# Masking local-attention scores on VectorE and subtracting the row maximum on GpSimd

## The chip, the cores and the metric

The kernel runs on one core of a Trainium2 chip. The metric is the device time of one execution in microseconds (us); lower is better. The engines have short names in the profile: PE is TensorE's matmul, PEld its weight load, DVE is VectorE, ACT is ScalarE, POOL is GpSimd and SP is SyncE, whose queue issues the DMAs.

## The reference

A first small attention (16 heads of width 8, softmax over the heads of one token) is followed by six layers of windowed attention with a feed-forward part, over 2 x 1024 tokens of width 128. All data are float32. Only the windowed attention of a layer matters here. Cut to that:

```python
# per layer: 16 heads of width 64, windows of 32 tokens; each window sees itself and the window before it
mask = (it < jb) | (it > jb + w) | (jb == -1)        # future, too far back, before the first token
sim = jnp.einsum('bhwie,bhwje->bhwij', bq, bk2) * QK_SCALE      # QK_SCALE = 8
sim = jnp.where(mask, -jnp.finfo(sim.dtype).max, sim)
attn = jax.nn.softmax(sim, -1)                       # over 64 keys
out = jnp.einsum('bhwij,bhwje->bhwie', attn, bv2)
```

So each query row has 64 scores per head, some of them masked, and the softmax subtracts the maximum of the row before the exponential.

## The kernel before, in words

There are three parts: `first_attention`, `layers` (the six layers, nearly all of the time) and `finish`. `layers` works on tiles of 128 tokens, 16 per layer, 96 in all, numbered n. Four tiles make a group of 512 tokens, which is the unit of the output projection and of the feed-forward part; there are 24 groups.

PSUM is one ring of four slots, each 128 x 1024 float32 (`ring`). PE works through one list written ahead, `ORDER`. It is made of steps i; a step takes, for different tiles, `q`, `PT`, `k`, `qT`, `W`, `O`, `kT`, `mean`, `y`, `v`, `var`, `S`, `h` in this order (`STEP`), each delayed by so many steps (`LATE`): `q` and `k` of tile i are projected in step i, the transposes `qT` and `kT`, the values `v` and the scores `S` of a tile come one step after its projection, and `PT` (the transpose of the probabilities) and `O` (their product with the values) three steps after it. The parts of a group come once in four steps: `W` in one step, `mean` and `var` in the next, `h` in the third (after `S`), `y` in the fourth. So the four steps of a group differ in length: below, the W step, the mean step, the h step and the y step are named by what PE does in them. A unit of PE's work waits until its slot of the ring was drained by whoever read the last result in it.

The path of one tile's scores, in the kernel before:

- PE, `S` (L956 to L973): eight bf16 matmuls of 512 columns write the mask into the slot (L962; `identb` picks the row of `mask`, four windows by two halves), then it waits for the copies of `qT` and `kT` and adds 64 products of q and k (L970; the trace has two records for each float32 matmul, so 128).
- DVE, `soft` (L842): negated row maximum `nm` from PSUM (L844), then the scores plus `nm` from PSUM to `prob` in SBUF (L849), which drains the slot.
- ACT, `exponentials` (L752, L754): waits for that drain, then exp of `prob` in place.
- DVE, `sums` (L852): row sums (L856) and reciprocals (L858).
- POOL, `normalise` (L683, L685): `prob` times the reciprocal, in place.
- PE, `PT` (L978), ACT copies it (L710), PE `O` (L988).

Every engine takes its instructions in the order of its own loop over i. What stands beside the scores in these loops:

```python
# POOL
each(lambda n: join(0, n), tile_at(i, "q"))      # L674: the two rotary halves of q added (join), then of k
each(lambda n: join(1, n), tile_at(i, "k"))
each(normalise, tile_at(i - 1, "S"))             # L685
each(lambda n: scale(0, n), tile_at(i, "q"))     # L680: q, then k, divided by its length
each(lambda n: scale(1, n), tile_at(i, "k"))
```

ACT's step is: square of q, copy of PT, square of k, copy of qT, exponentials, copy of O (L710), copy of kT (L739, and L743 for the first 32 columns of the next tile), ffn_square (L769) and ffn_rstd (L773, L775), copy of v, rsqrt (L723, L725), gelus. DVE's step is: rotation of q and of k (L826, L829), sums, centre, lengths (L837, L840), add_attention, add_ffn, affine (L877, L880), soft, gates (L887). `rsqrt` waits for L840, and `scale` waits for `rsqrt`. At the end of each layer POOL also makes the rotary tables of the next one (`tables`, L663 and L667).

Of the kernel before, what the change touches and what calls it, by code (L numbers as in the profile page):

```python
# [13 lines left out]
BF16 = mybir.dt.bfloat16  # L14
# [5 lines left out]
P = 128  # L20
B, N, D = 2, 1024, 128
T = B * N
GT = 512
# [60 lines left out]
def first_attention(nc, c, x, wqkv, wproj, bproj, weights):  # L84


    with ExitStack() as ctx:
# [16 lines left out]
        cleared, cast_ready, wT_filled, wT_ready = sem("p_cleared"), sem("cast_ready"), sem("wT_filled"), sem("wT_ready")  # L104
# [49 lines left out]
        with nc.Block() as block:  # L154
# [79 lines left out]
            def _(act):  # L234
                act.dma_start(c.ident[:], c.ident_dram).then_inc(w_loaded, 16)
                act.dma_start(win[:], wqkv.rearrange("(a p) m -> p a m", p=P)).then_inc(w_loaded, 16)
                act.dma_start(c.mask32[:], c.mask_dram).then_inc(w_loaded, 16)
# [73 lines left out]
            def _(dve):  # L311
# [55 lines left out]
                dve.wait_ge(w_loaded, 80)  # L367
                nc.vector.tensor_copy(c.identb[:], c.ident[:]).then_inc(cast_ready, 1)
                nc.vector.tensor_copy(c.mask[:], c.mask32[:]).then_inc(cast_ready, 1)
# [13 lines left out]
                dve.wait_ge(cast_ready, 2)  # L383
# [181 lines left out]
def layers(nc, c, wt):  # L565
# [4 lines left out]
    with ExitStack() as ctx:  # L570
# [10 lines left out]
        nm, rs = sb("nmax_l", [P, 2, 2, NC]), sb("rsum", [P, 2, NC, 2])  # L581
# [3 lines left out]
        gl, hh = sb("gelu", [P, 2, GT]), sb("hidden", [P, len(FCH), GT])  # L585
        kT_cleared, v_cleared = sem("kT_cleared"), sem("v_cleared")
# [32 lines left out]
        with nc.Block() as block:  # L619
# [35 lines left out]
            def _(pool):  # L655
# [26 lines left out]

                def normalise(n):  # L683
# [13 lines left out]
                for i in range(TILES + 3):  # L697
                    each(lambda n: join(0, n), tile_at(i, "q"))
# [8 lines left out]
            def _(act):  # L707
# [44 lines left out]
                def exponentials(n):  # L752
                    act.wait_ge(*read("S", n))
                    nc.scalar.activation(prob[:, n % 2], prob[:, n % 2], ACT.Exp, scale=8.0 * SS_SCALE).then_inc(exp_ready, 1)  # L754
# [56 lines left out]
            def _(dve):  # L811
# [30 lines left out]
                def soft(n):  # L842
                    dve.wait_ge(filled["S"], n + 1)
                    nc.vector.tensor_reduce(nm[:, n % 2], by_rc(unit("S", n)), AX.X, ALU.max, negate=True).then_inc(nm_ready, 1)  # L844
                    dve.wait_ge(nm_ready, n + 1)
                    if n >= 2:
# [3 lines left out]
                                            nm[:, n % 2, :, :, None].broadcast_to([P, 2, NC, 2 * WIN]), ALU.add).then_inc(drained[slot("S", n)], 1)  # L850
# [69 lines left out]
            def _(pe):  # L920
# [7 lines left out]
                for kind, n in ORDER:  # L928
# [27 lines left out]
                    elif kind == "S":  # L956
                        first_tile = int(n % QT == 0)
                        for j in range(WPT):
                            rows = first_tile if j == 0 else 0
                            for r in range(2):  # L960
                                half = slice(64 * r, 64 * r + 64)
                                nc.tensor.matmul(ps[32 * j:32 * j + 32, r * GT:(r + 1) * GT], c.identb[half, 64 * r:64 * r + WIN],  # L962
# [203 lines left out]
```

## Time and profile before

| | |
|---|---|
| median of 3 runs | 1831.44 us (1829.8 to 1835.4) |
| the profiled execution's own time | 1833.4 us |
| its span, first to last instruction | 1831.6 us |
| mean granted clock of TensorE | 0.967 of full speed |
| PE busy | 1689.8 us, 92% of the span |
| DVE, ACT, POOL busy | 1377.3, 1041.1 and 1134.5 us (75%, 57%, 62%) |
| layers, starts of the first and the last score matmul | 203.6 to 1759.3 us |

An engine's busy time counts its instructions from start to end; overlapping matmuls are counted once. The profile says of idle time which engine or DMA ended it; "issue" is idle time for which the profile shows no awaited instruction. A share over the whole span mixes steps of different kinds, so the rows further below are mostly from the order of time in single steps.

### The profile page before, as it was taken

What the parts mean: (1) busy time and instruction counts of PE and PEld (TensorE: products, weight loads), DVE (VectorE), ACT (ScalarE), POOL (GpSimd) and SP (SyncE); (2) the same over time, 40 slices, a digit from 0 to 9 for tenths busy, and PEclk for the clock granted to TensorE, in tenths of its full rate; (3) what the DMA queues carried; (4) which work ended last, traced back from release to release, by engine and by line L of the source; (5) the groups of instructions that cost most, each with busy time, mean ns of one, the idle gap of its engine ahead of it and who ended that gap; (6) DMA issues with size and microseconds to landing.
All of it is one profiled execution on the core that took longest, in us unless ns stands there. A gap on an engine that the chain in (4) does not pass through costs nothing. (4 is left out here: it accounts for less than half of the span.)

```text
span 1831.6 us, 67475 instructions
## 1 busy us (share of the span) xinstructions
PE 1689.8 (92%) x30124; PEld 1045.9 (57%) x30124; DVE 1377.3 (75%) x1486; ACT 1041.1 (57%) x1357; POOL 1134.5 (62%) x578
## 2 busy tenths in 40 slices
PE   6774899999999998999999999999999999999986
PEld 4551465656555665666656565565656665666552
DVE  2972897787777877778868778778787887887832
ACT  2223565567556556556657656566756765665643
POOL 4763987565656666567656667656675665665611
PEclk9996899999999999999999999999999999999988
DMA  5000122122222112221213222213221221221210
GB/s 149 1 1 0 38 71 54 37 54 85 66 54 54 48 44 89 65 52 50 55 49 88 65 56 54 54 37 90 66 65 37 55 54 48 65 70 40 54 37 23
DMA packets 75892, 99.55 MB, mean 54 GB/s; under 512 B 22486, under 2 KB 35540, under 8 KB 75476
## 3 DMA queue, kind: packets, MB, share of 16 engines
q1 hardware_dynamic: 74916, 94.91, 19.0%
q8 instruction: 238, 3.90, 0.9%
q14 instruction: 50, 0.41, 0.1%
q10 hardware_dynamic: 688, 0.33, 0.1%
HBM read 18.64 MB, written 1.05 MB: 11 GB/s over the span
## 5 line engine op out<-in xcount | busy, mean ns | idle before, releaser
L674 POOL TENSOR_TENSOR rot<-rot 128x1024 f32<-128x1024 f32 x192 | 453.1, 2371 | 279.9 <-DVE rot L829 279.8
L680 POOL TENSOR_TENSOR rot<-rot,rsqrt 128x1024 f32<-128x1024 f32 x192 | 363.8, 1916 | 262.1 <-ACT rsqrt L725 262.1
L941 PE MATMUL ring<-w_qkv,xsA 128*128 128x512 f32 x768 | 373.2, 610 | 4.5 <-PEq L154 4.5
L716 ACT ACTIVATE squares<-ring 128x1024 f32<-128x1024 f32 x192 | 197.1, 1027 | 195.9 <-PE ring L941 195.5
L826 DVE TENSOR_TENSOR rot<-ring,rope_layer 128x1024 f32<-128x1024 f32 x192 | 234.7, 1222 | 90.2 <-ACT squares L716 77.6
L829 DVE TENSOR_TENSOR rot<-ring,rope_layer 128x1024 f32<-128x1024 f32 x192 | 233.0, 1214 | 0.0
L844 DVE TENSOR_REDUCE nmax_l<-ring 128x16 f32<-128x1024 f32 x96 | 117.2, 1220 | 154.0 <-PE ring L970 154.0
L837 DVE TENSOR_REDUCE ss<-squares 128x16 f32<-128x1024 f32 x192 | 220.4, 1189 | 0.2 <-issue 0.2
L955 PE MATMUL ring<-ident,rot 128*128 128x128 f32 x1536 | 208.6, 280 | 12.7 <-POOL rot L680 7.2
L988 PEld LDWEIGHTS ring<-pT,v_win 64*64 64x64 f32 x9216 | 194.2, 138 | 45.1 <-issue 45.1
L988 PE MATMUL ring<-pT,v_win 64*64 64x32 f32 x9216 | 206.2, 223 | 13.2 <-issue 13.2
L955 PEld LDWEIGHTS ring<-ident,rot 128*128 128x128 f32 x1536 | 175.2, 143 | 68.7 <-issue 56.4
L710 ACT ACTIVATE oT_grp<-ring 128x1024 f32<-128x1024 f32 x96 | 98.4, 1026 | 183.7 <-PE ring L988 183.6
L941 PEld LDWEIGHTS ring<-w_qkv,xsA 128*128 128x128 f32 x768 | 134.0, 192 | 120.0 <-issue 113.4
L988 PE MATMUL ring<-pT,v_tok 64*64 64x32 f32 x3072 | 192.9, 222 | 2.5 <-issue 2.5
L685 POOL TENSOR_TENSOR l_prob<-l_prob,rsum 128x1024 f32<-128x1024 f32 x96 | 182.9, 1905 | 12.5 <-DVE rsum L858 12.5
L949 PE MATMUL ring<-w_qkv,xsA 128*128 128x512 f32 x384 | 182.4, 597 | 0.3 <-ACT qT L710 0.3
L970 PE MATMUL ring<-kT,qT 64*32 64x64 f32 x12288 | 145.1, 224 | 31.8 <-issue 31.8
L995 PE MATMUL ring<-oT_grp,w_o 128*128 128x512 f32 x384 | 168.8, 592 | 0.0
L988 PEld LDWEIGHTS ring<-pT,v_tok 64*64 64x64 f32 x3072 | 164.3, 138 | 2.1 <-issue 2.1
L970 PEld LDWEIGHTS ring<-kT,qT 64*32 64x32 f32 x12288 | 140.4, 105 | 40.1 <-issue 35.1
L710 ACT ACTIVATE v_tok<-ring 128x1024 f32<-128x1024 f32 x96 | 98.0, 1021 | 91.8 <-PE ring L949 91.5
(122 smaller groups left out, 2429.5 us busy)
## 6 DMA issues: line engine op xcount, KB each, us to landing
v_win<-v_tok SPq DMA_DIRECT2D x384, 128.0 KB, 2.4
v_win<-v_tok SPq DMA_DIRECT2D x384, 64.0 KB, 2.1
w_qkv<-in_L_ffn_Wqkv SPq DMA_DIRECT2D x18, 512.0 KB, 6.5
w_o<-in_L_ffn_Wo SPq DMA_DIRECT2D x24, 128.0 KB, 3.4
w<-in_L_ffn_W SPq DMA_DIRECT2D x6, 341.0 KB
xin<-in_L_attn_x SPq DMA_DIRECT2D x4, 256.0 KB, 4.6
rope<-in_rope SPq DMA_DIRECT2D x1, 1024.0 KB, 7.1
out<-e_rows SPq DMA_DIRECT2D x4, 256.0 KB, 2.3
```

Source lines behind the costliest of these rows:

```text
L674: nc.gpsimd.tensor_tensor(rot[:, x, n % 2, :], rot[:, x, n % 2, :], rot2[:, x, :], ALU.add).then_inc(rot_ready[x], 1)
L680: nc.gpsimd.tensor_tensor(hv, hv, yv[:, x * HEADS:(x + 1) * HEADS, None].broadcast_to([P, HEADS, DH]), ALU.mult).then_inc(unit_ready[x], 1)
L685: nc.gpsimd.tensor_tensor(prob[:, n % 2], prob[:, n % 2], rs[:, n % 2, :, :, None].broadcast_to([P, NC, 2, 2 * WIN]), ALU.mult).then_inc(p ...
L710: nc.scalar.activation(out, unit(kind, n) if in_ is None else in_, ACT.Copy).then_inc(drained[slot(kind, n)], 1)
L716: nc.scalar.activation(sqr[:, x, :], unit("qk"[x], n), ACT.Square).then_inc(sq_ready[x], 1)
L826: nc.vector.tensor_tensor(heads(rot[:, x, n % 2, :]), heads(unit(kind, n)), table(0), ALU.mult).then_inc(t1_ready[x], 1)
L829: nc.vector.tensor_tensor(heads(rot2[:, x, :]), heads(unit(kind, n))[:, :, ::-1, :], table(1), ALU.mult).then_inc(drained[slot(kind, n)], 1)
L837: nc.vector.tensor_reduce(ss[:, x * HEADS:(x + 1) * HEADS], sqr[:, x, :].rearrange("p (h d) -> p h d", h=HEADS), AX.X, ALU.add).then_inc(s ...
L941: m = nc.tensor.matmul(ps[:, h * GT:(h + 1) * GT], c.xsA[:, tile_col(n):tile_col(n) + P], wt.qkv[:, layer % 2, f:f + GT], start=True, stop ...
L955: m = nc.tensor.transpose(ps[:, ch * P:(ch + 1) * P], rot[:, x, n % 2, ch * P:(ch + 1) * P], c.ident[:])
L970: m = nc.tensor.matmul(ps[32 * j:32 * j + 32, r * GT + ch * 64:r * GT + ch * 64 + 64], qT[64 * r:64 * r + 64, ch, 32 * j:32 * j + 32], kT[ ...
L988: m = nc.tensor.matmul(ps[64 * a:64 * a + 64, col:col + 32], window(n, j, r)[:, ch + a, :], pT[64 * r:64 * r + 64, ch + a, 32 * j:32 * j + ...
```

## The change

The mask is no longer written by PE. DVE adds it to the scores while it moves them from PSUM to `prob` (which drains the slot), then takes the negated maximum from `prob` in SBUF. The maximum is subtracted by POOL, in place, in a new function `subtract_max`, which stands first in POOL's step. The exponential waits for that. The mask stays in float32 (the bf16 copies of identity and mask, and the two casts that made them, are gone), and its second variant, for the first tile of a sequence, now has the rule for the first window in its rows 0 to 31 alone. The score matmuls start their own sums (`start=True`).

```diff
@@ layers: buffers
-        nm, rs = sb("nmax_l", [P, 2, 2, NC]), sb("rsum", [P, 2, NC, 2])
+        nm, rs = sb("nmax_l", [P, 2, NC, 2]), sb("rsum", [P, 2, NC, 2])
+        centred_ready = sem("scores_centred")
@@ layers: GpSimd
+                def subtract_max(n):
+                    pool.wait_ge(nm_ready, n + 1)
+                    nc.gpsimd.tensor_tensor(prob[:, n % 2], prob[:, n % 2], nm[:, n % 2, :, :, None].broadcast_to([P, NC, 2, 2 * WIN]),
+                                            ALU.add).then_inc(centred_ready, 1)
...
                 for i in range(TILES + 3):
+                    each(subtract_max, tile_at(i - 1, "S"))
                     each(lambda n: join(0, n), tile_at(i, "q"))
@@ layers: ScalarE
                 def exponentials(n):
-                    act.wait_ge(*read("S", n))
+                    act.wait_ge(centred_ready, n + 1)
@@ layers: VectorE
                 def soft(n):
                     dve.wait_ge(filled["S"], n + 1)
-                    nc.vector.tensor_reduce(nm[:, n % 2], by_rc(unit("S", n)), AX.X, ALU.max, negate=True).then_inc(nm_ready, 1)
-                    dve.wait_ge(nm_ready, n + 1)
                     if n >= 2:
                         dve.wait_ge(filled["PT"], n - 1)
                         dve.wait_ge(rs_ready, n - 1)
                     nc.vector.tensor_tensor(prob[:, n % 2].rearrange("p c r k -> p r c k"), by_rc(unit("S", n)),
-                                            nm[:, n % 2, :, :, None].broadcast_to([P, 2, NC, 2 * WIN]), ALU.add).then_inc(drained[slot("S", n)], 1)
+                                            c.mask[:, int(n % QT == 0), None, None, :].broadcast_to([P, 2, NC, 2 * WIN]),
+                                            ALU.add).then_inc(drained[slot("S", n)], 1)
+                    dve.wait_ge(*read("S", n))
+                    nc.vector.tensor_reduce(nm[:, n % 2], prob[:, n % 2], AX.X, ALU.max, negate=True).then_inc(nm_ready, 1)
@@ layers: TensorE, kind S
-                        first_tile = int(n % QT == 0)
-                        for j in range(WPT):
-                            rows = first_tile if j == 0 else 0
-                            for r in range(2):
-                                half = slice(64 * r, 64 * r + 64)
-                                nc.tensor.matmul(ps[32 * j:32 * j + 32, r * GT:(r + 1) * GT], c.identb[half, 64 * r:64 * r + WIN],
-                                                 c.mask[half, rows, None, :].broadcast_to([64, NC, 2 * WIN]),
-                                                 start=True, stop=False, skip_group_check=True)
...
-                                        start=False, stop=(ch == NC - 1), skip_group_check=True)
+                                        start=True, stop=True)
@@ first_attention: VectorE
-                dve.wait_ge(w_loaded, 80)
-                nc.vector.tensor_copy(c.identb[:], c.ident[:]).then_inc(cast_ready, 1)
-                nc.vector.tensor_copy(c.mask[:], c.mask32[:]).then_inc(cast_ready, 1)
...
-                dve.wait_ge(cast_ready, 2)
@@ constants
-    start = np.where(j < 0, f(NEG), ordinary)
+    start = np.where((np.arange(P)[:, None] < WIN) & (j < 0), f(NEG), ordinary)
```

## Rows read from the trace of the kernel before

**Rows 1.** The page, busy time: engine, us (share of the span), instructions.

```profile
PE 1689.8 (92%) x30124; PEld 1045.9 (57%) x30124; DVE 1377.3 (75%) x1486; ACT 1041.1 (57%) x1357; POOL 1134.5 (62%) x578
```

**Rows 2.** A stretch: length, PE, PEld, DVE, ACT, POOL busy, granted clock, DMA.

```profile
500.00:800.00 300.00, 288.01 (x5428) 179.45 (x5426) 237.02 (x248) 183.62 (x232) 190.30 (x96) 0.98 0.22 59
```

**Rows 3.** Order of time after a W step's scores (start us, us): PE, ACT, POOL.

```profile
1019.58 0.41 PE L962 MATMUL ring<-mask,identb 64*32 64x512 bf16 x8
1019.80 1.46 PE L970 MATMUL ring<-kT,qT 64*32 64x64 f32 x128
...
1027.66 1.05 ACT L754 ACTIVATE l_prob<-l_prob 128x1024 f32<-128x1024 f32 x1
...
1021.25 3.77 POOL L680 TENSOR_TENSOR rot<-rot,rsqrt 128x1024 f32<-128x1024 f32 x2 [6.26 <-ACT rsqrt L725]
```

**Rows 4.** L970 in slices of 0.1 us: PE busy (count), PEld busy (count).

```profile
1019.70:1019.80 0.10, 0.00 (x0) 0.05 (x8) 1.00 0.00 0
1019.80:1019.90 0.10, 0.10 (x16) 0.09 (x13) 1.00 0.00 0
```

**Rows 5.** Instructions by line: count | busy us, mean ns | idle before.

```profile
L674 POOL TENSOR_TENSOR rot<-rot 128x1024 f32<-128x1024 f32 x192 | 453.1, 2371 | 279.9 <-DVE rot L829 279.8
...
L685 POOL TENSOR_TENSOR l_prob<-l_prob,rsum 128x1024 f32<-128x1024 f32 x96 | 182.9, 1905 | 12.5 <-DVE rsum L858 12.5
...
L849 DVE TENSOR_TENSOR l_prob<-ring,nmax_l 128x1024 f32<-128x1024 f32 x96 | 117.5, 1224 | 3.3
L844 DVE TENSOR_REDUCE nmax_l<-ring 128x16 f32<-128x1024 f32 x96 | 117.2, 1220 | 154.0 <-PE ring L970 154.0
L856 DVE TENSOR_REDUCE rsum<-l_prob 128x16 f32<-128x1024 f32 x96 | 116.0, 1209 | 3.8 <-ACT l_prob L754 3.8
...
L962 PE MATMUL ring<-mask,identb 64*32 64x512 bf16 x768 | 39.4, 387 | 0.1
```

**Rows 6.** A mean step's scores to an h step's, in order of time, four engines.

```profile
633.66 0.41 PE L962 MATMUL ring<-mask,identb 64*32 64x512 bf16 x8
...
645.40 0.41 PE L962 MATMUL ring<-mask,identb 64*32 64x512 bf16 x8
...
635.16 0.69 DVE L877 TENSOR_TENSOR f_xn<-f_xn,f_sd 128x512 f32<-128x512 f32 x1 [0.86 <-ACT f_sd L775]
...
636.49 3.77 POOL L680 TENSOR_TENSOR rot<-rot,rsqrt 128x1024 f32<-128x1024 f32 x2 [2.32 <-ACT rsqrt L725]
641.23 4.71 POOL L674 TENSOR_TENSOR rot<-rot 128x1024 f32<-128x1024 f32 x2 [0.97 <-DVE rot L829]
...
641.74 1.05 ACT L754 ACTIVATE l_prob<-l_prob 128x1024 f32<-128x1024 f32 x1
642.79 1.03 ACT L710 ACTIVATE oT_grp<-ring 128x1024 f32<-128x1024 f32 x1
...
644.77 0.38 ACT L743 ACTIVATE kT<-ring 128x256 f32<-128x256 f32 x1
```

**Rows 7.** The first steps of the layers, before group work, three engines.

```profile
217.76 3.77 POOL L680 TENSOR_TENSOR rot<-rot,rsqrt 128x1024 f32<-128x1024 f32 x2 [0.64 <-ACT rsqrt L725]
...
226.62 1.90 POOL L685 TENSOR_TENSOR l_prob<-l_prob,rsum 128x1024 f32<-128x1024 f32 x1
...
227.72 0.84 DVE L840 TENSOR_SCALAR ss<-ss 128x32 f32<-128x32 f32 x1
...
264.12 1.46 PE L970 MATMUL ring<-kT,qT 64*32 64x64 f32 x128
```

**Rows 8.** Waits of PE in the layers: us in total, times, longest.

```profile
PE ring L970 <- issue: 31.8, 21, 2.4
```

**Rows 9.** DVE at a layer's end, where POOL had no idle time.

```profile
565.12 2.45 DVE L877 TENSOR_TENSOR f_xn<-f_xn,f_sd 128x512 f32<-128x512 f32 x1
```

**Rows 10.** The last two steps with scores: POOL and ACT.

```profile
1746.56 3.77 POOL L680 TENSOR_TENSOR rot<-rot,rsqrt 128x1024 f32<-128x1024 f32 x2 [6.28 <-ACT rsqrt L725]
...
1750.69 1.05 ACT L754 ACTIVATE l_prob<-l_prob 128x1024 f32<-128x1024 f32 x1
```

More of the change, by code:

```diff
@@ L103, in first_attention @@
         x_loaded, w_loaded, const_loaded = sem("x_loaded"), sem("w_loaded"), sem("p_const_loaded")
-        cleared, cast_ready, wT_filled, wT_ready = sem("p_cleared"), sem("cast_ready"), sem("wT_filled"), sem("wT_ready")
+        cleared, wT_filled, wT_ready = sem("p_cleared"), sem("wT_filled"), sem("wT_ready")
         filled = {kind: sem(f"p_{kind}_filled") for kind in SIDE_KINDS}
@@ L236, in _ @@
                 act.dma_start(win[:], wqkv.rearrange("(a p) m -> p a m", p=P)).then_inc(w_loaded, 16)
-                act.dma_start(c.mask32[:], c.mask_dram).then_inc(w_loaded, 16)
+                act.dma_start(c.mask[:], c.mask_dram).then_inc(w_loaded, 16)
                 nc.scalar.preload_act_table_set(LN_EXP)
@@ L1103, in __init__ @@
         self.ident_dram, self.rope_dram, self.mask_dram = ident, rope, mask
-        self.ident, self.identb = sb("ident", [P, P]), sb("identb", [P, P], BF16)
+        self.ident = sb("ident", [P, P])
         self.ones_d, self.eps = sb("ones_d", [P, P]), sb("eps", [P, 1])
-        self.mask32, self.mask = sb("mask32", [P, 2, 2 * WIN]), sb("mask", [P, 2, 2 * WIN], BF16)
+        self.mask = sb("mask", [P, 2, 2 * WIN])
         self.rope = sb("rope", [P, QT, 4, DH])
```

## The prediction, made before the changed kernel ran

> **What bounds the kernel now.** I read the page first. PE is busy 92% of the span, DVE 75%, POOL 62% [rows 1]. A share over the whole span mixes stages, so I cut it: in a stretch within the layers PE is busy 288 of 300 us, DVE 237, POOL 190 [rows 2]. The view of waits then says what the missing 12 us are: mostly pauses in which PE waits for nothing that the profile shows, 21 of them (31.8 us) in the middle of the score matmuls [rows 8]. So in the layers PE sets the pace, step after step, and a gain has to come out of PE's list. The other engines matter only where their chain from the scores of one step to the kT copy of the next comes later than PE does.
>
> **What PE loses.** The eight mask matmuls of a tile are shown with 0.41 us, 39.4 us in all [rows 3, 5]. That is not what they cost, because the score matmuls begin before their shown end: the mask starts at 1019.58, the scores at 1019.80, so 0.22 us. Is that 0.22 real, or would the scores have been held by their weight loads anyway? The slices of 0.1 us answer: in 1019.70 to 1019.80 eight score loads are busy or done and no score matmul runs; in the next slice 16 matmuls run and loads go on [rows 4]. Eight weight sets sat ready, one for each part of the array, and waited for the mask matmuls. Without these the first score matmul can take their place. I take 0.22 us per tile; the bounds are 0 and 0.41. Over 96 tiles that is 21 us, with the bound 39 us.
>
> **What DVE does.** Maximum from PSUM and subtraction (1220 + 1224 ns) become mask addition and maximum from SBUF. The trace has no such addition, but the nearest, L849, also takes one operand from PSUM and a broadcast one from SBUF: 1224 ns. The maximum from SBUF is nearest to the row sum L856: 1209 ns [rows 5]. The sum is unchanged (2.44 against 2.43 us). The slot is now drained by the first of the two, 1.2 us sooner; PE rarely waits for that slot, so I give nothing for it. The two casts go from the start, before the layers: nothing.
>
> **What POOL gains.** 96 instructions on 128x1024, one operand broadcast. The nearest is L685, same tile, same broadcast, 1905 ns; the bound above is L674, two full operands, 2371 ns; there is no shorter row of this size on POOL, so the bound below is the value itself [rows 5]. I take 1.91 us: 183 us more on POOL, 62% to 72% of the span. It stands ahead of both joins, so joins, normalise and scale queue behind it, and behind it on ACT, since the exponential waits for it, stand the copies of O and of kT, for which the next scores wait. So each kind of step has to be read for when this chain ends.
>
> A rule speaks against this move. The GPSIMD Engine Reference of the Trainium skill (4.1, Engine selection) keeps elementwise work with two inputs on VectorE, as about twice as slow on GpSimd, and its section 3.1 has 4497 ns for 2048 elements: as an estimate, 2.25 us here. The trace agrees that GpSimd is the slower (1905 against DVE's 1224 ns), less so for the broadcast form; by the page's figure the sum below would be some 6 us worse.
>
> **W step and y step.** POOL's scales run from 1021.25 for 3.77 us, to 1025.02; the subtraction then ends at 1026.95. The exponential began at 1027.66, and would be wanted at 1027.44 with the mask gone [rows 3]. Hidden, with 0.5 us to spare. The first join slips by some 0.2 us, nothing waits for it. At the h step the exponential's time is far later than that. So three kinds of step keep their 0.22 us.
>
> **Mean step to h step.** Here PE needs only 11.74 us from mask to mask (633.66 to 645.40), and POOL's scales start late, at 636.49, because rsqrt comes after the feed-forward work on ACT. They end at 640.26, the subtraction at 642.2. The exponential began at 641.74, so it slips by 0.49 us, and ACT has no hole behind it: O's copy started at 642.79, the last part of kT's copy ended at 645.15 [rows 6]. Now 645.64, and the scores, which began at 645.62 behind a mask at 645.40, begin at 645.69. PE, with the mask of the mean step gone as well, could have begun them at 645.40 - 0.22 = 645.18. So a clean pair of steps loses 0.51 us and ends about where it ended before. If a pause of PE falls in the mean step, the chain has time and nothing is lost. Reading the mean steps one by one, 10 of the 21 pauses fall there [rows 8], so 14 of 24 groups are clean: 14 x 0.51 = 7.2 us; bounds 0 and 24 x 0.51 = 12.2.
> The joins there slip by 1 us (POOL is free at 642.2, the join began at 641.23 [rows 6]), normalise too, but after the h step's scores PE has six long matmul pairs before it needs POOL again.
>
> **First steps.** Before step 7 no group work pads the steps. POOL's round was: normalise ends at 228.52, L840 at 228.56, then rsqrt (0.64 us idle), scales 3.77, joins 4.71, normalise 1.90 [rows 6, 7], 11.0 us and small gaps. L840 shows how it closes: it ran 0.84 us, until the moment at which normalise ended [rows 7]. With 1.91 us more the round is 13.0 us, over PE's 11.74. The first subtraction delays the joins, so POOL's scales of step 2 slip from 217.76 to about 218.5; three rounds on, those of step 5 start at 257.5, subtraction ends 263.2, kT is copied 3.4 us later (641.74 to 645.15 above) and tile 5's scores start at 266.65 instead of 264.12 [rows 7]: +2.5 us, with no mask gain for tiles 0 to 6. In step 7 PE's W work covers it again. Bounds +1 and +6.
>
> **Layer ends and the tail.** At a layer's end POOL makes rotary tables and the exponential will wait for them. PE lost time there already, and DVE's L877 took 2.45 instead of 0.69 us while POOL was busy throughout [rows 6, 9]; the chain shifts but the old collision may go, so I take +0.7 in all; the bounds are -5 (L877's 1.76 us too many gone at three ends) and +10 (the whole 1.91 us at five). In the tail there is no q to cover the chain: scales 1746.56 to 1750.33, subtraction to 1752.3, exponential at 1752.3 instead of 1750.69 [rows 10]. After it ACT's copies and ffn_square, then var, then tile 95's scores: +1.6, less the 0.2 of its own mask: +1.3.
>
> **Sum.** 87 tiles (7 to 93) x 0.225 = -19.6; mean steps +7.2; start +2.5; layer ends +0.7; tail +1.3: -7.9 us. The profiled execution took 1833.4 us, 1.8 more than its span, and lies 0.1% above the median; against the median 1831.44 the forecast is 1823.5, I say 1824 (-0.4%). This kernel's measurement tells 0.3% (5.5 us) from no change: 1826 and 1837 are the borders.
>
> **Rivals.**
>
> *All hidden.* Pauses of PE fall in more mean steps, or the slot drained sooner helps at layer ends: -21 us and little against it, 1812. For it: the drain 1.2 us sooner is sure, and pauses will move since the list is 768 matmuls shorter. Against: the start and the tail have no cover. If the pauses shrink as well (31.8 us in this line), 1808.
>
> *No PE gain.* Scores bound by something else in the first 0.22 us: nothing saved, start +2.5, mean steps +1 (645.69 against 645.62, 14 times), ends and tail +2.2 gives 1837. Against: the eight loads that stood ready [rows 4].
>
> *Subtraction at 2371 ns.* 0.47 us more on 14 mean steps (6.6), four first rounds (1.9), the tail (0.5): 1833. The 0.5 us of the W step would be just used up. For it: the two operands of an addition in L674; against: the broadcast of L685.
>
> *Slower: POOL blocks DVE.* In the trace DVE's L877 grows from 0.69 to 2.45 us when POOL has no hole [rows 6, 9]. It runs at 635.16 in the mean step, in a hole of POOL of 2.32 us that ends at 636.49, so begins at 634.17 [rows 6]. If joins and normalise slip by over 1.0 us there, L877, then the maximum and all of the chain are 1.8 us late. Twelve groups of it: 21 us, 1845; all: 1866. Against: I find a slip of 0.1 to 0.2 us. Advanced Engine Details and Errata of the Trainium skill (VectorE Performance Modes, Mode Summary) has a rule for it: the second port of VectorE is shared with GpSimd and their instructions block each other; the trace agrees, 2.45 against 0.69 us.
>
> **Chances.** Forecast 0.45, its own range 1815 to 1832; all hidden 0.20; 2371 ns 0.15; no PE gain 0.10; POOL blocks DVE 0.10. Faster: 0.27 of the forecast, 0.20, and 0.02 = 0.49. Same: 0.16 + 0.10 + 0.05 = 0.31. Slower: 0.20. Range: 1808 (all hidden, fewer pauses) to 1842 leaves out the far end of the last rival and of the bounds.
>
> **What would show it.** Right: L962 gone, the scores' 1.46 us unchanged, starting where the mask did; subtraction 1.9 us on POOL; scores after a clean mean step held until kT's copy ends, with PE idle some 0.5 us; first rounds 13 us. Wrong: PE idle before qT or PT for POOL in ordinary steps, L877 above 0.69 us, or the pauses adding up to 10 us more or less than before; I can't foresee these, and they alone can move the result by as much as the forecast.

## The result: slower by 0.8%

| | kernel before | changed kernel |
|---|---|---|
| median, same chip | 1833.42 us (1829.8 to 1837.44) | 1849.65 us (1842.0 to 1850.26) |
| ratio | | 1.0078 [1.0043, 1.0114] |
| profiled execution, span | 1833.4, 1831.6 us | 1842.0, 1840.2 us |
| mean granted clock | 0.967 | 0.964 |

Forecast was 1824 us, a ratio of 0.9959, with a range up to 1842. A second comparison of the same two kernels gave 1.0084 [1.0059, 1.011] (below, e5). The change costs 14 to 15 us, where 8 were to be gained. The profiled execution is the fastest of the changed kernel's four (the others took 1849.34 to 1850.26 us), so its trace holds 8.6 us of the loss and not all of it.

The page of the changed kernel, busy time, beside [rows 1]: PE has lost 15.5 us of work, POOL has gained 172.7. POOL stands at 71% (72% was forecast) and is far from being full.

```profile
PE 1674.3 (91%) x29356; PEld 1029.5 (56%) x29356; DVE 1379.3 (75%) x1484; ACT 1039.0 (56%) x1357; POOL 1307.2 (71%) x674
```

Its instructions by line, beside [rows 5]. The last column is the one to read: the exponential L757 now waits 30.2 us in all for the subtraction L682.

```profile
L682 POOL TENSOR_TENSOR l_prob<-l_prob,nmax_l 128x1024 f32<-128x1024 f32 x96 | 182.8, 1904 | 8.1 <-DVE nmax_l L854 7.9
...
L850 DVE TENSOR_TENSOR l_prob<-ring,mask 128x1024 f32<-128x1024 f32 x96 | 117.3, 1221 | 136.5 <-PE ring L966 133.9 <-issue 2.3
L854 DVE TENSOR_REDUCE nmax_l<-l_prob 128x16 f32<-128x1024 f32 x96 | 117.2, 1220 | 3.3
...
L757 ACT ACTIVATE l_prob<-l_prob 128x1024 f32<-128x1024 f32 x96 | 101.0, 1052 | 30.4 <-POOL l_prob L682 30.2
...
L881 DVE TENSOR_TENSOR f_xn<-f_xn,f_sd 128x512 f32<-128x512 f32 x24 | 16.6, 693 | 24.8 <-ACT f_sd L778 24.8
```

PE's waits in the layers (us in total, times, longest), beside [rows 8]. L966 is the old L970, the scores. Three things are new: 16.3 us in front of L998, the `var` matmul, three times 4.0 and once 3.1 us and two short ones; longer pauses at the scores, 37.0 us for the same 21 as before (31.8); and short waits for kT's last copy.

```profile
PE ring L966 <- issue: 37.0, 21, 2.6
PE ring L998 <- ACT f_sd L772: 16.3, 6, 4.0
...
PE ring L966 <- ACT kT L746: 3.4, 10, 1.1
```

One wait is gone. The kernel before has this one, three times, each behind a table step (572.06, 841.87, 1108.33 us), where DVE drained the slot of the scores late:

```profile
PE ring L955 <- DVE l_prob L849: 5.1, 3, 2.1
```

**Where these waits are.** All long waits for `f_sd` end in a step in which POOL makes the rotary tables (303.63, 566.93, 1102.87, 1367.02 us). The text above puts the tables "at a layer's end", which was a slip: it is step 7 of each layer's 16 (`i % LT == 7`), five times in all; in the fifth (tile 39) a pause of 1.79 us at 827 us and work at the lower clock had made PE late itself, so it waited 0.30 us at 840.48. The sixth wait (0.78 us, 1765.22) is in the tail. The order of time in the second of them, POOL of the changed kernel (start us, us):

```profile
555.83 1.28 POOL L660 TENSOR_TENSOR rope_layer<-rope,qk_scales 128x512 f32<-128x512 f32 x1
557.06 1.43 POOL L664 TENSOR_TENSOR rope_layer<-rope,qk_scales 128x256 f32<-128x256 f32 x2
558.44 1.28 POOL L660 TENSOR_TENSOR rope_layer<-rope,qk_scales 128x512 f32<-128x512 f32 x1
559.67 1.42 POOL L664 TENSOR_TENSOR rope_layer<-rope,qk_scales 128x256 f32<-128x256 f32 x2
561.05 1.90 POOL L682 TENSOR_TENSOR l_prob<-l_prob,nmax_l 128x1024 f32<-128x1024 f32 x1
562.91 4.66 POOL L671 TENSOR_TENSOR rot<-rot 128x1024 f32<-128x1024 f32 x2
```

ACT of the changed kernel, same step:

```profile
557.64 1.03 ACT L713 ACTIVATE qT<-ring 128x1024 f32<-128x1024 f32 x1
562.98 1.06 ACT L757 ACTIVATE l_prob<-l_prob 128x1024 f32<-128x1024 f32 x1 [4.31 <-POOL l_prob L682]
563.95 1.00 ACT L713 ACTIVATE oT_grp<-ring 128x1024 f32<-128x1024 f32 x1
564.85 1.02 ACT L742 ACTIVATE kT<-ring 128x1024 f32<-128x1024 f32 x1
565.75 0.41 ACT L746 ACTIVATE kT<-xsA 128x256 f32<-128x256 f32 x1
566.16 0.63 ACT L772 ACTIVATE f_sd<-f_xn 128x512 f32<-128x512 f32 x1
```

PE of the changed kernel, from the wait to the projections behind it:

```profile
561.99 1.88 PE L953 MATMUL ring<-w_qkv,xsA 128*128 128x512 f32 x4
566.93 1.10 PE L998 MATMUL ring<-f_sd,ones_d 128*128 128x512 f32 x2 [3.06 <-ACT f_sd L772]
567.96 1.48 PE L966 MATMUL ring<-kT,qT 64*32 64x64 f32 x96
570.62 0.68 PE L966 MATMUL ring<-kT,qT 64*32 64x64 f32 x32 [1.19 <-issue]
571.23 3.78 PE L945 MATMUL ring<-w_qkv,xsA 128*128 128x512 f32 x4
```

And ACT of the kernel before in the same step, where the exponential had nothing to wait for:

```profile
557.00 1.03 ACT L710 ACTIVATE qT<-ring 128x1024 f32<-128x1024 f32 x1
557.92 1.05 ACT L754 ACTIVATE l_prob<-l_prob 128x1024 f32<-128x1024 f32 x1
```

The tables fill POOL from 555.83 to 561.05. The subtraction stands behind them in POOL's order, the exponential behind the subtraction, and behind the exponential in ACT's order stand the copies of O and of kT and `ffn_square`, which writes `f_sd`. PE needs that one at 563.87 and gets it at 566.93. The last line of PE's rows shows a second price: the four projections of 512 columns take 3.78 us where the same work takes 1.98 in the kernel before. The windows of the changed kernel say why; the third figure from the end is the granted clock, full while PE stood still, then 0.57, the lower level of 1.2 GHz for most of the stretch:

```profile
564.00:568.00 4.00, 1.07 (x8) 0.34 (x11) 3.89 (x5) 2.79 (x5) 4.00 (x3) 1.00 0.00 0
568.00:576.00 8.00, 6.82 (x142) 4.23 (x142) 5.10 (x6) 3.53 (x6) 6.64 (x4) 0.57 0.29 70
```

**The steps that went as forecast.** A clean mean step of the changed kernel, scores at 971.72 and again at 983.51, so 11.79 us (before 11.74). Scales late, subtraction behind them, exponential 0.51 us late, last kT copy at 982.98: the chain of the prediction.

```profile
974.55 3.76 POOL L677 TENSOR_TENSOR rot<-rot,rsqrt 128x1024 f32<-128x1024 f32 x2 [2.32 <-ACT rsqrt L728]
978.27 1.90 POOL L682 TENSOR_TENSOR l_prob<-l_prob,nmax_l 128x1024 f32<-128x1024 f32 x1
980.21 1.06 ACT L757 ACTIVATE l_prob<-l_prob 128x1024 f32<-128x1024 f32 x1 [0.51 <-POOL l_prob L682]
982.98 0.39 ACT L746 ACTIVATE kT<-ring 128x256 f32<-128x256 f32 x1
```

The other three kinds of step are each 0.19 to 0.21 us shorter (between starts of scores: 18.61 to 18.40, 13.51 to 13.31, 19.46 to 19.27).

**Where the time was lost and regained.** The scores of tile 5 start at 264.90 (before 264.12); those of tile 8, behind the first table step, at 318.40 (before 311.82): 6.6 us in a few steps. Of these, 3.6 come between tiles 5 and 6, ahead of the table step, with a pause of 2.0 us at the scores and a fall of the clock at 268.1. By tile 22 the difference is back at 0.5 us (550.61 against 550.07); then it is 2.1 at tile 24 (583.33), 4.1 at 38, nothing at 54, 1.6 at 72, and 8.8 at 94 (1753.94 against 1745.12). In that last stretch no table is made: from 1382 to 1755 us the pauses at the scores are 11.9 us (six) against 6.4 (four).

**What the table steps cost in the traces.** From the scores of tile 6 to those of tile 8, and so for tiles 22, 38, 54 and 70, the five stretches add up to 150.2 us before and 155.3 in the changed kernel (155.8 when it was profiled again, as e5 below). The new waits of 15.5 us are there, but the kernel before had its own: the 5.1 us above, with two falls of the clock behind them, and scores that began late. So in the traces the table steps cost the change 5 to 6 us net.

### The profile page after: what moved, and what is told of

Same layout as the page of the kernel before. It is cut to its first block and busy times, and to the rows that moved or that the text cites. A ratio compares the mean times of both kernels' runs of the same rounds, so it can differ in the third digit from the quotient of the medians.

```text
span 1840.2 us, 66032 instructions
## 1 busy us (share of the span) xinstructions
PE 1674.3 (91%) x29356; PEld 1029.5 (56%) x29356; DVE 1379.3 (75%) x1484; ACT 1039.0 (56%) x1357; POOL 1307.2 (71%) x674
## 5 line engine op out<-in xcount | busy, mean ns | idle before, releaser
L677 POOL TENSOR_TENSOR rot<-rot,rsqrt 128x1024 f32<-128x1024 f32 x192 | 361.4, 1904 | 263.7 <-ACT rsqrt L728 263.7
L671 POOL TENSOR_TENSOR rot<-rot 128x1024 f32<-128x1024 f32 x192 | 451.5, 2371 | 117.9 <-DVE rot L832 117.1
L840 DVE TENSOR_REDUCE ss<-squares 128x16 f32<-128x1024 f32 x192 | 220.4, 1189 | 0.0
L850 DVE TENSOR_TENSOR l_prob<-ring,mask 128x1024 f32<-128x1024 f32 x96 | 117.3, 1221 | 136.5 <-PE ring L966 133.9
L966 PEld LDWEIGHTS ring<-kT,qT 64*32 64x32 f32 x12288 | 130.9, 106 | 117.0 <-issue 114.6
L682 POOL TENSOR_TENSOR l_prob<-l_prob,nmax_l 128x1024 f32<-128x1024 f32 x96 | 182.8, 1904 | 8.1 <-DVE nmax_l L854 7.9
L966 PE MATMUL ring<-kT,qT 64*32 64x64 f32 x12288 | 150.0, 229 | 40.4 <-issue 37.0
```

The lines of the kernel that those rows point to most:

```text
L671: nc.gpsimd.tensor_tensor(rot[:, x, n % 2, :], rot[:, x, n % 2, :], rot2[:, x, :], ALU.add).then_inc(rot_ready[x], 1)
L677: nc.gpsimd.tensor_tensor(hv, hv, yv[:, x * HEADS:(x + 1) * HEADS, None].broadcast_to([P, HEADS, DH]), ALU.mult).then_inc(unit_ready[x], 1)
L682: nc.gpsimd.tensor_tensor(prob[:, n % 2], prob[:, n % 2], nm[:, n % 2, :, :, None].broadcast_to([P, NC, 2, 2 * WIN]), ALU.add).then_inc(ce ...
L840: nc.vector.tensor_reduce(ss[:, x * HEADS:(x + 1) * HEADS], sqr[:, x, :].rearrange("p (h d) -> p h d", h=HEADS), AX.X, ALU.add).then_inc(s ...
L966: m = nc.tensor.matmul(ps[32 * j:32 * j + 32, r * GT + ch * 64:r * GT + ch * 64 + 64], qT[64 * r:64 * r + 64, ch, 32 * j:32 * j + 32], kT[ ...
```

## The experiments

Ratios are to the kernel before, run on the same chip in the same batch, with a 95% interval; 0.1% is 1.8 us. The diffs are against the changed kernel unless said otherwise.

### Which part costs: e1 to e4

**e1**, the mask matmuls put back (as in the kernel before, with its bf16 copies), all else as changed; the mask is added twice:

```diff
...
+                                nc.tensor.matmul(ps[32 * j:32 * j + 32, r * GT:(r + 1) * GT], c.identb[half, 64 * r:64 * r + WIN],
+                                                 c.mask[half, rows, None, :].broadcast_to([64, NC, 2 * WIN]),
+                                                 start=True, stop=False, skip_group_check=True)
```

> The changed kernel with the eight mask matmuls of each tile put back on PE (the mask is then added twice, by PE and by VectorE; results stay the same). It prices the matmuls alone. Theory A (PE sets the pace in most steps, the removed matmuls are worth 0.21 us per tile, as the steps between two scores show: 18.40 us after against 18.61 before): slower than the changed kernel by 12 to 18 us, about 1864 us, since the first steps and the clean mean steps, where the kT copy ends last, don't feel it. Rival (the chain over POOL and ACT sets the pace in most steps): within 4 us of the changed kernel, about 1850 us.

Measured: 1.0073 [1.0048, 1.0098]. As fast as the changed kernel, so theory A fell: in the changed kernel the whole gain on PE is worth nothing that can be measured (the two ratios together tell some 7 us).

**e2** leaves out the subtraction, and the factor in the exponent is 1:

```diff
-                    each(subtract_max, tile_at(i - 1, "S"))
-                    act.wait_ge(centred_ready, n + 1)
-                    nc.scalar.activation(prob[:, n % 2], prob[:, n % 2], ACT.Exp, scale=8.0 * SS_SCALE)...
+                    act.wait_ge(nm_ready, n + 1)
+                    nc.scalar.activation(prob[:, n % 2], prob[:, n % 2], ACT.Exp, scale=1.0)...
```

> The changed kernel without POOL's subtraction of the maximum; the exponential waits for VectorE's maximum instead, and its scale is 1 to keep values finite. It leaves out the subtraction (and the factor in the exponent). Theory B (the loss is the late chain subtraction, exponential, copies of O and kT, in the first steps, in the step with the rotary tables and in clean mean steps): 20 to 28 us faster than the changed kernel, about 1825 us or less, 8 or more below the kernel before, and no wait of the variance matmul for ffn_square. Theory C (the loss is pauses of PE with no awaited instruction, whose places moved with the shorter list): at most 8 to 12 us faster than the changed kernel, about 1839 us, and the pauses still add up to over 50 us.

Measured: 0.9953 [0.9927, 0.998]. The subtraction costs 1.3% (from 1.0078 or 1.0084), 23 to 24 us; the prediction had 11.7 for all its effects.

**e3**, the tables made in two halves, in steps 9 and 13 of a layer, the subtraction where it is:

```diff
-                def tables(layer):
+                def tables(layer, parts=(0, 1)):
-                    for x in range(2):
+                    for x in parts:
-                    if i % LT == 7 and i // LT + 1 < DEPTH:
-                        tables(i // LT + 1)
+                    if i % LT in (9, 13) and i // LT + 1 < DEPTH:
+                        tables(i // LT + 1, (int(i % LT == 13),))
```

> The changed kernel with the rotary tables of the next layer made in two halves, at steps 9 and 13 of a layer's 16 in place of all at step 7. Theory B: the four waits of some 4 us of the variance matmul go, 6 to 12 us faster than the changed kernel (1840 us). Theory C: no change beyond 3 us.

Measured: 0.9952 [0.9927, 0.9976], 23 to 24 us faster, twice what theory B expected. The waits of PE in e3 show that the long ones named above are gone:

```profile
PE ring L966 <- issue: 39.3, 22, 2.6
...
PE ring L966 <- ACT kT L746: 2.8, 9, 1.0
...
PE ring L998 <- ACT f_sd L772: 0.9, 1, 0.9
```

**e4**, the subtraction of a tile between the scales of q and of k, a step earlier in POOL's list:

```diff
-                    each(subtract_max, tile_at(i - 1, "S"))
                     each(lambda n: scale(0, n), tile_at(i, "q"))
+                    each(subtract_max, tile_at(i, "S"))
                     each(lambda n: scale(1, n), tile_at(i, "k"))
```

> The changed kernel with POOL's subtraction moved one place forward in time, between the scale of q and the scale of k of the step before; it is then done 1.9 us sooner, the scale of k 1.9 us later. Theory B: exponentials and kT copies are on time in the clean mean steps and in the table step, PE idle there goes: 8 to 15 us faster than the changed kernel (1837 us). Rival: the scale of k becomes late for the kT transposes, which PE then waits for: no gain or slower. Theory C: no change beyond 3 us.

Measured: 1.0038 [1.0008, 1.0068], some 8 us faster, at the edge of what the intervals tell. The wait for `f_sd` is gone, others have come. PE's waits in e4, those for POOL:

```profile
PE ring L974 <- POOL l_prob L687: 12.2, 4, 3.5
...
PE ring L959 <- POOL rot L677: 6.0, 12, 2.0
```

The exponential is on time, but the joins and normalise of the table step still stand behind 5.2 us of tables and a subtraction, so now the probabilities reach PE late.

### Does the split belong to the change? e5 to e8

e3 alone proves little: the tables may hurt the kernel before as well. **e5** is the changed kernel again. **e6** is the kernel before with e3's split. **e7** is e1 with the split. **e8** is e2 with the split. Their edits are those above.

> The changed kernel itself, timed beside the three others of this set. Expected 0.6 to 1.0% above the kernel before, about 1843 us, as when first timed (ratio 1.0078).

> The kernel before, with the rotary tables made in two halves at steps 9 and 13 of a layer. It tells how much of the gain of the split in the changed kernel is a gain for any kernel. The kernel before loses in the step after its tables too (17.65 us to the next scores where a clean one takes 11.74, three times in the trace). Theory B (the tables and the subtraction together make the chain late, more than in the kernel before): it gains 8 to 16 us, less than the changed kernel gains, and lies at 1815 us, below the changed kernel with the split (1819.7 us) by up to 6 us. Rival D (the tables alone are the cause of all of the loss): it gains as much as the changed kernel does or more, and lies 10 us or more below it.

> Mask matmuls back on PE (mask added twice, results the same), with the split tables: the price of the matmuls where the chain of the table step is out of the way. Theory A (0.21 us per tile wherever PE sets the pace): 12 to 20 us slower than the changed kernel with the split (1819.7 us), about 1836 us. Rival (their time is given back elsewhere): within 5 us of it.

> Changed kernel without the subtraction (left out, and the factor in the exponent is 1) and with split tables. Beside the changed kernel with the split (1819.7 us) it prices the subtraction in the first steps, the clean mean steps and the tail alone. Theory B: 10 to 15 us faster, about 1807 us (first steps 6, clean mean steps 5, tail 1). Theory C (pauses of PE, whichever their places): within 5 us.

Measured: e5 1.0084 [1.0059, 1.011]; e6 0.9951 [0.9932, 0.9971]; e7 0.9973 [0.995, 0.9995]; e8 0.9928 [0.9902, 0.9954].

The split gives the kernel before 0.5% (9 us) and the changed kernel 1.3% (23 to 24 us). So the split is worth 14 to 15 us more in the changed kernel: as much as the whole result. The same comparison with shifted instruction lists (e12, e16 to e18 below) gives 1.20% against 0.42%, 14 us again. Each of the two is a difference of four ratios and good to some 7 us. The traces, one execution each, agree for the changed kernel and not for the kernel before: the five stretches with the tables take 134.4 us in e3 and 133.5 in e9 (155.3 and 155.8 with the tables together), 131.6 in e6 (150.2). How the 14 to 15 us divide between the table steps and later ones therefore stays open. With the tables out of the way, the subtraction costs 0.24 to 0.31% (e3 and e9 below against e8: 4.4 to 5.7 us), and the mask matmuls cost 0.14 to 0.21% (e7 against e3 and e9: 2.6 to 3.9 us, less than the intervals can tell from zero, and far from 19.6).

Put side by side, the runs show that the two parts of the change don't simply add up (the kernels in the first column without the subtraction on POOL do it on DVE, in place of the mask addition):

| ratio to the kernel before | PE writes the mask | PE doesn't |
|---|---|---|
| tables together, no subtraction on POOL | 1 (kernel before) | 0.9953 (e2) |
| tables together, subtraction on POOL | 1.0073 (e1) | 1.0078, 1.0084 (changed kernel) |
| tables split, no subtraction on POOL | 0.9951 (e6) | 0.9928 (e8) |
| tables split, subtraction on POOL | 0.9973 (e7) | 0.9952, 0.9959 (e3, e9) |

With the tables together, leaving out the mask matmuls gains 8.6 us where POOL subtracts nothing, and nothing where it does; and the subtraction costs 13 us with them, 23 to 24 without. With the tables split both prices are small in either case.

### Where PE's gain is: e9 to e12, e14, e15

**e9** is e3 again. **e10** is e7 with eight mask matmuls of 8 columns in place of 512, which are no part of the sums:

```diff
-nc.tensor.matmul(ps[32 * j:32 * j + 32, r * GT:(r + 1) * GT], c.identb[half, 64 * r:64 * r + WIN],
-                 c.mask[half, rows, None, :].broadcast_to([64, NC, 2 * WIN]), start=True, stop=False, ...)
+nc.tensor.matmul(ps[32 * j:32 * j + 32, r * GT:r * GT + 8], c.identb[half, 64 * r:64 * r + WIN],
+                 c.mask[half, rows, 0:8], start=True, stop=True)
```

**e11** has e4's and e3's edits together. **e12** is e3 with 16 tiny matmuls once in the whole program, ahead of the first `qT`, so that everything behind them stands elsewhere in PE's instruction list:

```diff
+                        if x == 0 and n == 0:
+                            for _ in range(16):
+                                nc.tensor.matmul(ps[0:32, 0:8], c.ident[:, 0:32], c.ident[:, 0:8], start=True, stop=True)
```

> The changed kernel with the tables in two halves, once more, as the base that the three others of this set are compared with. Expected at 0.995 of the kernel before, as the first time (0.9952).

> The changed kernel with split tables and with eight matmuls per tile put back that have the same form as the mask matmuls but 8 columns in place of 512; the score matmuls overwrite what they write, so results stay the same. PE's instruction list is then as long as with real mask matmuls, but they take next to no time. Theory T (the 0.22 us that the mask matmuls ran covered part of the refills of PE's instructions, so it is their time that shortened the pauses): the pauses without awaited instruction add up to 50 us or more, and the time is that of the split kernel within 4 us. Rival (the places of the refill borders in the list matter): pauses back to 40 to 46 us, some 8 us faster.

> Split tables and the subtraction between the scale of q and the scale of k. With the tables alone out of the way the kT copies of clean mean steps still end last, so if theory B holds they come 1.9 us sooner here: 3 to 8 us faster than the split kernel (0.992 of the kernel before) and no wait for the kT copy. Rival: the scale of k comes late instead and PE waits for it at the kT transposes; then the same or slower.

> The split kernel with 16 tiny float32 matmuls (64 PE instructions, a quarter of a refill of 16 KB) put where PE waits 6 us anyway, ahead of the first qT transposes of the layers; they move all later places in the list against the refills. Theory T: pauses and time within 4 us of the split kernel, since the places drift through a whole refill over the groups anyway. Rival (places matter): over 6 us off, either way.

Measured: e9 0.9959 [0.9936, 0.9982]; e10 0.9968 [0.9945, 0.999]; e11 0.9937 [0.9915, 0.996]; e12 0.9931 [0.9907, 0.9955]. e10 lies between e7 and e3 and can't be told from either, and its pauses, 48.1 us in all, lie between the two values that were expected: it leaves open whether the matmuls' length or their number counts. e11 is 0 to 4 us faster than e3 and e9, less than forecast and within the intervals, though in it PE no longer waits for kT's copies. e12 is 4 to 5 us faster than e3 and e9, which decides for neither side.

**e14** is e11 with the mask matmuls back (e1's edit); **e15** is e11 again.

> Mask matmuls back on PE, with the subtraction between the scales and the tables split: their price where no kT copy ends last. Theory A, pure (0.21 us a tile): 18 us slower than the same kernel without them (0.9937), 1.0035. Theory A with refills (half of it is given back as longer pauses and a lower clock): 5 to 10 us slower, about 0.998. Rival (no price at all): within 3 us.

> Changed kernel with the subtraction between the scales and the tables split, once more beside the others, as their base and as the candidate for the fastest. Expected at 0.993 to 0.995 of the kernel before.

Measured: e14 1.0 [0.9979, 1.0022]; e15 0.9953 [0.9934, 0.9972]. Against e11 and e15 the mask matmuls cost 0.47 to 0.63% here, 8.6 to 11.5 us: about half of PE's gain is there. Why more than in e7 is not shown: the copies are on time, but a clean mean step takes 11.86 us in e14 and 11.85 in e15, since it now waits for POOL's scales. PE's waits in e14, the scores' pauses first:

```profile
PE ring L978 <- issue: 32.7, 21, 2.1
PE ring L996 <- issue: 12.6, 17, 2.3
PE ring L963 <- POOL rot L681: 4.4, 3, 2.0
```

and in e15:

```profile
PE ring L966 <- issue: 37.3, 22, 2.4
PE ring L984 <- issue: 13.9, 20, 2.3
PE ring L959 <- POOL rot L677: 8.3, 13, 2.0
```

Without the mask matmuls the pauses are 5.9 us longer in these two lines, and POOL's scales hold PE in ten more places.

### The order in the table step, and the place in the list: e13, e16 to e18

**e13**: in table steps alone, the subtraction goes ahead of the tables.

```diff
+                    if i % LT != 8 or i // LT + 1 >= DEPTH:
                         each(subtract_max, tile_at(i - 1, "S"))
...
                     if i % LT == 7 and i // LT + 1 < DEPTH:
+                        subtract_max(i - 1)
                         tables(i // LT + 1)
```

**e16** is e6 with e12's 16 tiny matmuls, **e17** the kernel before with them, **e18** the changed kernel with them.

> The changed kernel with one thing moved: in the five steps with rotary tables the subtraction stands ahead of the tables in place of behind them. Theory B2 (two losses at the tables: some 14 us because exponential, copies, ffn_square and variance wait behind tables and subtraction, and the 9 us that the kernel before has there too because the joins come late): 10 to 16 us faster than the changed kernel (1.0084 of the kernel before), so about 1.001, with the variance matmul no longer waiting for ffn_square. Rival (joins behind 5.3 us of tables and 1.9 of subtraction are all of it): no gain beyond 3 us.

> The kernel before with split tables and with the 16 tiny matmuls ahead of the first qT transposes, which shift its instruction list as in the run that came out faster than expected (0.9931 against 0.9959). Theory T (places don't matter, that run was chance or its first steps): within 4 us of the kernel before with split tables (0.9951). Rival (places of the refills matter): over 5 us off.

> The kernel before with nothing but the 16 tiny matmuls ahead of the first qT transposes of the layers. With split tables they were worth 0.5% (0.9898 against 0.9951), so the places of refills matter. Expected here 0.993 to 0.998 of the kernel before; if it is 0.999 or more, the gain of the shift was bound to the split tables.

> The changed kernel with the same 16 tiny matmuls. If the loss of the change (1.0084 as it stands) is its chain at the rotary tables and not an unlucky place of the refills, it stays 0.6 to 1.2% slower than the kernel before with the same shift. If places are all of the loss, the two lie within 0.3% of each other.

Measured: e13 1.0048 [1.0028, 1.0067]; e16 0.9898 [0.9879, 0.9918]; e17 0.994 [0.9918, 0.9962]; e18 1.0051 [1.0033, 1.0068].

e13 wins back 0.30 to 0.36%, some 6 us of the 14 to 15, at the edge of what the intervals tell and less than theory B2 expected. In its waits of PE, normalise, behind the subtraction and the tables, takes over:

```profile
PE ring L976 <- POOL l_prob L687: 7.4, 4, 2.9
...
PE ring L1000 <- ACT f_sd L774: 0.9, 1, 0.9
```

The shift was meant to do nothing. It gives 0.6% to the kernel before, 0.5% to it with the split, 0.3% to the changed kernel with or without it. So places in the list matter, against theory T. The verdict on the change stands: with the shift in both, e18 against e17 is 1.0051 / 0.994 = 1.011.

## Why the prediction was wrong

**The step that failed: "Layer ends and the tail ... so I take +0.7 in all; the bounds are -5 ... and +10".** By the ratios the tables cost the change 14 to 15 us (e3 and e6 together), each time good to some 7 us; by the two traces of the changed kernel 5 to 6. Either is far above +0.7. The queue was named ("the exponential will wait for them"), but not followed: tables 5.2 us, subtraction 1.9, then four ACT instructions, the last of them ahead of `var`. A count from [rows 9]'s surroundings was to be had: the exponential began at 557.92, POOL came to the joins behind the tables at 560.43, so a subtraction there would end at 562.3, so the exponential 4.4 us late, five times, less what slack there was. PE waited 4.0 us three times, 3.1 and 0.3. The bound of 10 took the 1.91 us of the subtraction alone, as if the tables did not stand ahead of it. The other half of the term came true: the collision in [rows 9] did go (L881 takes 693 ns in the mean over all 24, where the kernel before had 958), and with it the 5.1 us that PE had waited for the slot of the scores, close to the bound of -5. It saved ACT nothing, since the exponential was later still. That the wait for the exponential is one part is what e13 says (6 us, barely clear of noise). That joins and normalise behind tables and subtraction are another is read from the waits in e4 and e13; the lower clock in or behind each of the four long waits (from 302.2, 568.4, 1100.9 and 1367.2 us) is in its price and was not measured apart.

**The term that was mis-sized, by at least as much: "87 tiles (7 to 93) x 0.225 = -19.6".** Each step is 0.19 to 0.21 us shorter when nothing else holds PE, so the reading of [rows 4] was right. Worth in the whole kernel: nothing in the changed kernel (e1), 2.6 to 3.9 us with the tables split (e7), 8.6 to 11.5 us with the subtraction between the scales too (e14). Part goes to the clean mean steps, as forecast (+7.2), but seven of them at 0.26 us are 1.8 us. Another part, it seems, goes to PE's pauses. Summed over all lines between 203 and 1750 us, kernels with the full mask matmuls (before, e1, e6, e7, e14, e16, e17) have 38.9 to 46.0 us of them, the twelve without them have 48.7 to 60.0, and e10 with its short ones 48.1. At the scores there are about as many, 1.5 us each before and 1.8 after; over all lines they are 35 before and 42 after, so they also became more. A pause that ends at a set time would swallow the work taken away in front of it. That is my reading and not shown: no experiment separates it, and the sums don't order the times (e12 has the longest, 60.0, and is faster than e3 and e9 with 54.2 and 55.3). The prediction named the risk ("alone can move the result by as much as the forecast") and gave it no term.

**First steps +2.5, mean steps +7.2, tail +1.3.** Together 11.0 us; the subtraction with the tables split costs 4.4 to 5.7 (e8). POOL's round in the first steps is 12.8 us (scales at 242.06, 254.84, 267.62; forecast 13.0), and counted from the scores of tile 0, which start 1.7 us earlier in this trace, tile 5 is 2.5 us late (3.0 in e5). That the size fits is luck: 1.9 of it come in one step, between tiles 1 and 2, with one pause of 2.0 us, and not from rounds adding up. A clean mean step is held by kT's copy, as forecast, but it costs 0.26 us (11.79 against 11.53 in e2), not 0.51: from the start of the exponential to the end of kT's copy ACT took 3.16 us, and the prediction had carried over 3.41 from the kernel before; and only seven of the 24 are clean in either trace, not 14. The prediction had counted only pauses at the scores against them. The tail costs 1.1 us (scores of tile 94 to those of tile 95: 12.3 against 11.2).

**Prices and covers.** Subtraction 1904 ns (1.91 forecast), so the rival at 2371 ns is out, and so is the 2.25 us estimated from the Trainium skill (GPSIMD Engine Reference, 3.1): for this form the measurement decides. Mask addition and maximum 1221 + 1220 ns (2.44 forecast). POOL blocking DVE at L877 (now L881) did not happen; DVE's L840 (now L843) did grow, from 681 to 830 ns in the mean. The W step hides its subtraction.

**The sum again**, in measured terms: tables +14 to 15, other costs of the subtraction +4.4 to 5.7, mask matmuls -2.6 to -3.9 gives +15 to +18 us; measured +14 to +15. This is no test of its own: the first term is taken from the same ratios as the result, and the other two only have to make up the difference between e3 and e6, 0.2 to 1.5 us, where they give 0.5 to 3.1.

**No version of the change that was run beats the kernel before with the same help.** With the split, changed kernel and kernel before are equal (0.9952 and 0.9959 against 0.9951). The best without mask matmuls is e12 (0.9931); e11 has 0.9937, and 0.9953 when run again (e15). The fastest of all is e16, the kernel before with split tables and the 16 tiny matmuls: 0.9898, 1810.09 us.

## What to carry to other kernels

An instruction added to an in-order queue is to be followed through every kind of step, the rare ones first: here the split of rare work in 5 steps of 96 was worth as much as the whole result, and in three of them PE waited 4.0 us behind an instruction of 1.9 us, since all that stood ahead of it (7 us with its own) counted. Time taken off the engine that sets the pace is only an upper bound where that engine also pauses for reasons of its own; put the work back as an experiment to see what it is worth. And before believing 0.5%, shift the instruction list by some harmless instructions: that alone moved these kernels by 0.3 to 0.6%.

## What the runs showed of the hardware

**PE's pauses end behind packets of the instruction queue.** PE at the scores of the changed kernel: 127 records, then 2.24 us of nothing, then the last one.

```profile
508.65 1.46 PE L966 MATMUL ring<-kT,qT 64*32 64x64 f32 x127 [0.20 <-ACT kT L746]
...
512.35 0.21 PE L966 MATMUL ring<-kT,qT 64*32 64x64 f32 x1 [2.24 <-issue]
```

The transfers of the changed kernel from 509.5 to 513 us, by queue (packets, MB, share), hold one packet of the instruction queue, of 16 KB:

```profile
q8 instruction: 1, 0.02, 2.1%
```

and over the whole span, by the page:

```profile
q8 instruction: 232, 3.80, 0.9%
```

Each of the 35 pauses in the kernel before and the 42 in the changed one, between 203 and 1755 us, ends 1.2 to 1.6 us after such a packet has ended. Packets are far more frequent than pauses (223 in that stretch of the changed kernel, some 6.4 us apart), so most of them hold nothing up. By Advanced Engine Details and Errata of the Trainium skill (ISA Cache) a cache line is 16 KB, 256 instructions; the trace agrees with the 16 KB (3.80 MB in 232 packets). That PE waits for these instructions, and that the packet ends the pause, is inferred from this timing.

**The clock falls after PE stood idle.** The pause above is followed by work at a mean granted clock of 0.72:

```profile
508.00:512.00 4.00, 1.91 (x129) 1.34 (x128) 3.85 (x3) 1.63 (x4) 3.84 (x2) 1.00 0.11 26
512.00:518.00 6.00, 5.65 (x10) 2.33 (x10) 3.19 (x3) 2.42 (x5) 5.52 (x3) 0.72 0.44 121
```

In the profile's record the clock goes to 1.2 GHz for some us at a time. From 203 to 1745 us that happened 6 times in the kernel before, 12 times in the changed kernel, twice in e16 and 3 times in e15; the mean clock over the span is 0.967, 0.964, 0.978 and 0.976. Each of the 18 falls in the first two lies in an idle stretch of PE of 1.7 to 4.0 us or at most 1.7 us behind it. It fits that the fastest of these kernels have the fewest falls, but no run separates the falls from the waits and pauses ahead of them, and why 16 matmuls more make for fewer of them stays open.
